# Partial sums and root of the second norm in PSUM, no mean subtraction in the third layer, and a whole first chunk

### Which function is being tuned?

```python
def _L2_conv_ref(x, mask, ln_g, ln_b, Wl, Wr, Wlg, Wrg, Wog, on_g, on_b, Wo):
    xn = _layernorm(x, ln_g, ln_b)
    m = mask[..., None]
    left = xn @ Wl * m * jax.nn.sigmoid(xn @ Wlg)
    right = xn @ Wr * m * jax.nn.sigmoid(xn @ Wrg)
    out_gate = jax.nn.sigmoid(xn @ Wog)
    out = jnp.einsum('bikd,bjkd->bijd', left, right)
    out = _layernorm(out, on_g, on_b) * out_gate
    return out @ Wo
# the first and fourth layers: gate * (layernorm(product) @ W + bias)
# the second: product + sigmoid(product @ og) * (layernorm(product) @ op + bias)
x = x + _L0_conv_ref(_gn(x), ...)   # then _L1, _L2, _L3 in the same way
```

### What was edited?

The first chunk is one piece: VectorE scales one half, ScalarE the other. The group norm's root is written in fused steps, with the scale and bias ahead of its last factor. VectorE masks two of sixteen half chunks (13 and 15) in place of one. Some partial sums of the second norm and its reciprocal root lie in PSUM in place of SBUF (in the layers where GpSimd normalizes chunks, the second half of the root is written to SBUF as well). In the third layer the mean is no longer subtracted: a matrix w_last that centres and scales is applied to the transposed chunk in a projection of its own, before gate and output projection. Three of eight output gates are projected before the product in place of one; where the second norm's chunks were all normalized first, only three are now, but for the second layer. The output weights of the first layer are copied by ScalarE.

```diff
-EARLY_GATES = 1
+EARLY_GATES = 3
...
-PIECES = [(0, 0, BL // 2), (0, BL // 2, BL)] + [(t, 0, BL) for t in range(1, T)]
...
+MASKED_BY_DVE = (13, 15)
...
-            return (2, 3) * (T // 2) if GATE_FROM_PRODUCT[l] else (2, 3, 2, 3, 6, 7, 2, 3)
...
+            return (2, 3) * (T // 2) if GATE_FROM_PRODUCT[l] else (2, 0, 1, 2, 6, 7, 2, 6)
+
+        def parts_bank(l):
+
+            bank = ps[:, 0 if GATE_FROM_PRODUCT[l] else 3]
+            return [bank[:, N * n:N * (n + 1)] for n in (1, 2, 3)]
+
+        def rs2_bank(l):
+
+            return None if GATE_FROM_PRODUCT[l] else ps[:, 3, 0:N]
...
+                    for n in range(2 * T):
+                        if n in MASKED_BY_DVE:
+                            continue
...
-                for t in range(T if GATE_FIRST[l] else 0):
-                    pool.wait_ge(s_mean2, 1)
-                    i = slice(IC * t, IC * (t + 1))
-                    pool.tensor_tensor(z2[:, i], product[:, i], mean2[:, i].unsqueeze(2).broadcast_to([P, IC, C]),
-                                       ALU.subtract).then_inc(s_centred, 1)
-
...
-                        pool.wait_ge(s_rs2, 2 * (l + 1))
+                        pool.wait_ge(s_rs2_pool, sum(n > 0 for n in POOL_NORMS[:l + 1]))
...
+                    first = CH // 2 if p == 0 else 0
+                    if p == 0:
...
+                    act.activation(xg[:, p % 2, first:], chunk(xT, p)[:, first:], ACT.Identity, bias=gbias[:],
                                    scale=gscale[:]).then_inc(s_xg, 1)
...
+                    act.activation(w_last[:], in_ps[:, 2, 0:P], ACT.Copy).then_inc(s_w_last, 1)
...
-                for t in range(early):
+                    if t == T - 2 and early:
+                        output_gate(0)
+                    if t + 4 < T:
+                        square(t + 4)
+                    if t + 2 < T:
+                        high_part(t + 2)
+
+                for t in range(1, early):
                     output_gate(t)
...
+                if l == 0:
+                    act.wait_ge(s_wps, 4)
+                    for k in range(LAYERS):
+                        if not GATE_FIRST[k]:
+                            act.activation(w_out[:, k].rearrange("p g c -> p (g c)"), pos_ps[:, 0, P * k:P * (k + 1)], ACT.Copy)
+                            last = act.activation(out_shift[:, k:k + 1], shift_ps[:, k:k + 1], ACT.Identity,
+                                                  bias=out_bias[:, k:k + 1])
+                    last.then_inc(s_wout, 1)
...
+                    if t >= 2:
+                        act.wait_ge(s_out, T * l + t - 1)
+                    act.activation(z2T[:, t % 2], pos_ps[:, t % 2], ACT.Copy).then_inc(s_z2T, 1)
...
-                    if GATE_FIRST[l]:
-                        last_projection(t)
+                    if GATE_FIRST[l] and t >= 1:
+                        last_projection(t - 1)
+                if GATE_FIRST[l]:
+                    last_projection(T - 1)
...
-                for n in range(ROOT_STEPS):
-                    after_last()
-                    root_step(n, gvar[:], [groot[:, k] for k in range(4)], gpow[:])
+                guess, term, step, step_scale, step_bias = (groot[:, k] for k in range(5))
                 after_last()
-                mark(vector.tensor_scalar(gscale[:], gpow[:], ROOT, None, ALU.mult))
-                vector.scalar_tensor_tensor(gbias[:], gmean[:], -ROOT, gpow[:], ALU.mult, ALU.mult).then_inc(s_gnorm, 1)
+                n = mark(vector.tensor_scalar(guess.bitcast(I32), gvar[:].bitcast(I32), -0.5, GUESS, ALU.mult, ALU.add))
+                mark(vector.tensor_scalar(gvar_b[:], gvar[:], STEP_B ** 2, None, ALU.mult))
+                vector.wait_ge(dve, n)
+                mark(vector.scalar_tensor_tensor(term, guess, guess, gvar[:], ALU.mult, ALU.mult))
+                after_last()
+                n = mark(vector.scalar_tensor_tensor(step, term, -STEP_A, guess, ALU.add, ALU.mult))
+                vector.wait_ge(dve, n)
+                n = mark(vector.scalar_tensor_tensor(term, step, step, gvar_b[:], ALU.mult, ALU.mult))
+                mark(vector.tensor_scalar(step_scale, step, ROOT, None, ALU.mult))
+                mark(vector.scalar_tensor_tensor(step_bias, gmean[:], -ROOT, step, ALU.mult, ALU.mult))
+                vector.wait_ge(dve, n)
+                mark(vector.scalar_tensor_tensor(guess, term, -10.0 / 3.0, term, ALU.add, ALU.mult))
+                after_last()
+                mark(vector.scalar_tensor_tensor(gscale[:], guess, 5.0, step_scale, ALU.add, ALU.mult))
+                vector.scalar_tensor_tensor(gbias[:], guess, 5.0, step_bias, ALU.add, ALU.mult).then_inc(s_gnorm, 1)
                 vector.wait_ge(dve, done[0])
                 vector.wait_ge(s_gnorm, l + 1)
-                vector.tensor_scalar(xg[:, 0, 0:N * blocks(0)], piece(xT, 0), gscale[:], gbias[:], ALU.mult,
+                vector.tensor_scalar(xg[:, 0, 0:CH // 2], xT[:, 0:CH // 2], gscale[:], gbias[:], ALU.mult,
                                      ALU.add).then_inc(s_xg_first, 1)
...
-                for n in range(2, ROOT_STEPS):
+                for n in range(3, ROOT_STEPS):
                     deviation(0, n)
-                    deviation(1, n - 2)
+                    deviation(1, n - 3)
                 normalize(0)
+                deviation(1, 5)
+                channel_sums(2)
                 deviation(1, 6)
+                variance(2)
                 deviation(1, 7)
...
-                deviation(4, 1, 2)
+                def apply_mask(n):
+                    if l == 0:
+                        vector.wait_ge(s_mask, 16)
+                    vector.wait_ge(s_op, 2 * T * l + n + 1)
+                    half = operands[:, :, IH * n:IH * (n + 1)]
+                    vector.tensor_tensor(half, half, mask[:, l, IH * n:IH * (n + 1)].unsqueeze(1).broadcast_to([P, O, IH]),
+                                         ALU.mult).then_inc(s_masked, 1)
...
+                    if MASKED[l] and 2 * t + 1 in MASKED_BY_DVE:
+                        apply_mask(2 * t + 1)
...
-
-                    if l == 0:
-                        vector.wait_ge(s_mask, 16)
-                    vector.wait_ge(s_op, 2 * T * (l + 1))
-                    half = operands[:, :, N - IH:]
-                    vector.tensor_tensor(half, half, mask[:, l, N - IH:].unsqueeze(1).broadcast_to([P, O, IH]),
-                                         ALU.mult).then_inc(s_masked, 1)
-
...
+                in_psum = parts_bank(l)
...
-                sums(0, 2, 0)
-                n = sums(2, 4, 1)
-                squares(3, 0)
+                sums(0, 2, in_psum[0])
+                n = sums(2, 4, part[:, 0, 0])
+                squares(3, in_psum[2])
                 vector.wait_ge(dve, n)
-                add(sums2[:, 0, 0], part[:, 0, 0], part[:, 0, 1])
-                n = sums(4, NB - PE_SUMS, 2)
-                squares(6, 1)
+                add(in_psum[1], part[:, 0, 0], in_psum[0])
+                n = sums(4, NB - PE_SUMS, part[:, 0, 1])
+                squares(6, part[:, 1, 0])
                 vector.wait_ge(dve, n)
-                n = add(sums2[:, 0, 1], sums2[:, 0, 0], part[:, 0, 2])
-
+                n_sum = add(sums2[:, 0, 1], part[:, 0, 1], in_psum[1])
+                vector.wait_ge(s_part_sq, 3 * l + 2)
+                n_sq = add(in_psum[2], part[:, 1, 0], in_psum[2])
                 vector.wait_ge(s_sq2, (len(POOL_SQUARES) - 1) * (l + 1))
-                n_pool = mark(vector.tensor_reduce(part[:, 1, 3], sq2_sum[:, len(POOL_SQUARES) % 2],
-                                                   AX.X, ALU.add))
-                vector.wait_ge(s_part_sq, 3 * l + 2)
-                add(sums2[:, 1, 0], part[:, 1, 0], part[:, 1, 1])
-                squares(7, 2)
-                vector.wait_ge(dve, n_pool + 1)
-                n_sq = add(sums2[:, 1, 1], sums2[:, 1, 0], part[:, 1, 3])
-                vector.wait_ge(dve, n)
+                n_pool = mark(vector.tensor_reduce(part[:, 1, 1], sq2_sum[:, len(POOL_SQUARES) % 2], AX.X, ALU.add))
+                vector.wait_ge(dve, n_sum)
                 vector.wait_ge(s_prod_sum, l + 1)
-                n_total = add(sums2[:, 0, 0], sums2[:, 0, 1], sum_ps)
-                vector.wait_ge(dve, n_sq)
+                total, total_sq = (sums2[:, n, 0] for n in range(2))
+                n_total = add(total, sums2[:, 0, 1], sum_ps)
+                vector.wait_ge(dve, n_pool)
+                n_sq = add(total_sq, part[:, 1, 1], in_psum[2])
+                vector.wait_ge(dve, n_total)
+                n_mean = mark(vector.scalar_tensor_tensor(var2[:], total, -1.0 / C ** 2, total, ALU.mult, ALU.mult))
+                squares(7, part[:, 1, 2])
+                vector.wait_ge(dve, n_mean)
+                n_both = mark(vector.scalar_tensor_tensor(var2[:], total_sq, 1.0 / C, var2[:], ALU.mult, ALU.add))
+
+                halves = slice(0, N // 2), slice(N // 2, N)
```

(151 more changed lines are left out.)

129 lines of the change are left out of this document (45 added, 84 removed).

### Where does the old version spend its time?

How to read it: one execution, slowest core, us unless ns; L and a number is a source line. 1 busy time by engine, 2 the same in 40 slices (tenths; PEclk the granted TensorE clock), 3 DMA queues, 4 the chain that set the end, 5 groups by cost and what they waited for, 6 DMA issues and landing times.

```text
span 332.7 us, 4873 instructions
## 1 busy us (share of the span) xinstructions
PE 274.1 (82%) x1604; PEld 190.6 (57%) x1604; DVE 270.5 (81%) x777; ACT 182.2 (55%) x315; POOL 145.6 (44%) x128
## 2 busy tenths in 40 slices
PE   5798878999778977967997897897476779999984
PEld 2576665955346865935544676592342357769542
DVE  4679996799879994798587899579898689965984
ACT  1158654954058753963604775495254268658641
POOL 0303777637401677671740167767265000004376
PEclk9859999999999999997999999999589999999999
DMA  7400000000000000000000000000000000000005
GB/s 240 148 1 2 0 0 3 2 1 0 0 2 0 2 2 0 3 0 0 0 3 0 0 2 1 2 0 0 0 1 2 0 1 2 0 2 0 3 33 219
DMA packets 3050, 5.63 MB, mean 17 GB/s; under 512 B 465, under 2 KB 593, under 8 KB 3026
## 3 DMA queue, kind: packets, MB, share of 16 engines
q1 hardware_dynamic: 3026, 5.33, 4.6%
HBM read 3.23 MB, written 2.10 MB: 16 GB/s over the span
## 4 chain that ended last, share of the span: by engine, by line
DVE 57%; PE 28%; ACT 8%; issue 4%; DMA 2%; SPq 1%; DVEq 0%
DVE operands L627 8%; DVE zp L619 6%; PE ps L996 5%; DVE rs L595 5%; PE ps L889 4%; PE ps L987 4%; PE ps L945 3%; DVE bn L775 3%; PE ps L865 3%; DVE root L514 2%; PE ps L919 2%; DVE sums L708 2%; DVE part L700 2%; DVE operands L797 2%; DVE operands L766 2%
## 5 line engine op out<-in xcount | busy, mean ns | idle before, releaser
L328 POOL TENSOR_TENSOR operands<-operands,mask 128x512 f32<-128x512 f32 x45 | 57.1, 1285 | 67.0 <-DVE operands L627 42.8
L889 PE MATMUL ps<-w_operand,zT 64*128 64x256 f32 x512 | 66.1, 394 | 3.1 <-DVE operands L627 2.6
L889 PEld LDWEIGHTS ps<-w_operand,zT 64*128 64x128 f32 x512 | 50.4, 190 | 12.3 <-issue 9.6
L627 DVE TENSOR_TENSOR operands<-ps,sig 128x512 f32<-128x512 f32 x64 | 42.1, 683 | 11.2 <-ACT sig L390 11.2
L390 ACT ACTIVATE sig<-ps 128x512 f32<-128x512 f32 x64 | 38.1, 595 | 20.5 <-PE ps L889 20.5
L371 ACT ACTIVATE xg<-xT,gbias,gscale 128x512 f32<-128x512 f32 (+1 forms) x32 | 24.9, 779 | 35.3 <-DVE gbias L583 35.3
L358 POOL TENSOR_TENSOR xT<-xT,operands 128x512 f32<-128x512 f32 x28 | 35.7, 1297 | 17.2 <-ACT operands L468 12.9
L865 PE MATMUL ps<-const,xg 128*128 128x128 f32 x256 | 37.9, 297 | 4.9 <-ACT xg L371 2.5
L865 PEld LDWEIGHTS ps<-const,xg 128*128 128x128 f32 x256 | 33.2, 204 | 12.5 <-DVE xg L586 5.2
L987 PEld LDWEIGHTS ps<-const,operands 128*128 128x128 f32 x128 | 17.2, 157 | 30.7 <-issue 18.4
L873 PE MATMUL ps<-const,zp 128*128 128x128 f32 x128 | 22.0, 290 | 15.2 <-DVE zp L619 14.3
(11 more groups left out here) (102 smaller groups left out, 474.5 us busy)
## 6 DMA issues: line engine op xcount, KB each, us to landing
xT<-in_x SPq DMA_DIRECT2D x8, 256.0 KB, 4.5
out<-xT SPq DMA_DIRECT2D x8, 256.0 KB, 2.0
w_in_raw<-in_w_in SPq DMA_DIRECT2D x1, 320.0 KB, 5.2
w_out_raw<-in_w_out SPq DMA_DIRECT2D x1, 320.0 KB, 5.6
const<-in_const SPq DMA_DIRECT2D x1, 259.0 KB
mask<-in_mask SPq DMA_DIRECT2D x1, 192.0 KB, 5.3
vec<-in_vec SPq DMA_DIRECT2D x1, 10.5 KB
bias_row<-in_bias SPq DMA_DIRECT2D x1, 2.5 KB
```

The costliest lines, as they stand in the source:

```text
L328: pool.tensor_tensor(half, half, m, ALU.mult).then_inc(s_masked, 1)
L627: vector.tensor_tensor(to, half_of(h, 0), sig[:, h].rearrange("p b (o g) -> p b o g", g=G), ALU.mult).then_inc(s_op, 1)
L889: last = pe.matmul(to, z, w_operand[own, l], start=True, stop=True)
```

### How long did it take before?

| | |
|---|---|
| median of 3 runs | 335.95 us |
| the profiled execution | 334.49 us, span 332.7 us |
| busy PE, weight loads, DVE, ACT, POOL | 274.1, 190.6, 270.5, 182.2, 145.6 us |
| chain that ended last | DVE 57%, PE 28%, ACT 8%, issue 4%, DMA 2% |
| mean granted TensorE clock | 0.963 |

### What was predicted before the run?

VectorE was taken to bound most of each layer, slowed partly by GpSimd. Terms 7 - 1 + 3 + 0.8 + 4 + 2.4 + 3.2 - 1 = 18.4 us took 335.95 to 317.6; allowing for new waits, 319 us, range 312 to 327.

### Did it help?

Run time went down by 5.3%.

The kernel takes 317.94 us median (316.59 to 319.34, 4 runs) against 335.93 us beside it: ratio 0.9471, 95% interval 0.942 to 0.9522. The forecast was 319 us. The profiled execution, the fastest of the four, took 316.59 us, span 314.8 us, so the span fell by 17.9 us.

A forecast was written before the change was run, and what follows sets the result against it.

The forecast's parts named there:

- The third layer's mean subtraction on GpSimd: Third layer's second norm: removing it was to save about 1.7 us on each of four VectorE pairs, 7 us.
- operations with two sources in SBUF: Third layer, VectorE: pairs at 2.09 instead of 0.35 us, read as both sources in SBUF, waiting for GpSimd to end.
- The third layer's output: Third layer: a second projection per chunk, two matmuls of 0.62 us at most on TensorE, charged 1 us.
- The second layer's output: Second layer: 1 us gained from interleaving output work and projecting two more gates early.
- interleaving the output work and projecting gates early: Output work: 1.5 us gained in the first and last layer each, 1 us in the second, 4 us in all.
- The whole first chunk: Start of each layer: first projection no sooner, but nine small operations off VectorE, 0.8 us a layer, 3.2 us.
- The early gate: Two more gates projected early, counted with interleaving as a 4 us gain over first, second and last layers.
- the masks: Mask of one more block on VectorE, falling into idle time in the tail, charged 1 us in all.
- PSUM for sums and root: Second norm: partial sums and reciprocal root partly in PSUM; 0.7 us per layer taken for the sums, 3 us.
- The output weights: First layer: output weights go to ScalarE, gaining 0.8 us.
- The group norm: Group norm's root in each of four layers: about three 0.19 us steps leave the chain, 0.6 us each, 2.4 us.
- one term with 7 us: Third layer: without the mean subtraction, four slow VectorE pairs each regain about 1.7 us, on the path.

### Why was the prediction right, and which terms were mis-sized?

**The main cause.** The third layer's mean subtraction on GpSimd cost VectorE its speed, as forecast. With the eight subtractions put back the kernel took 326.56 us, 8.6 us more than the changed 317.94; with the same subtractions written to a buffer that nobody reads it took 328.55 us, and the third layer's stretch from product to next statistics was 44.76 us in place of 36.08 us, just as with the real ones (44.78 us). So the removal is worth 8.7 us by itself, the largest part of the 17.9 us by which the profiled span fell; the whole stretch, with the added projection in it, fell from 44.54 to 36.08 us. It isn't a wait for the result: pairs of small VectorE operations of 0.35 us took up to 2.09 us for exactly as long as GpSimd was busy. With the root's variables laid so that every step but one has a source in PSUM, the same GpSimd work cost only 2.0 us in that stretch, and only the step with both sources in SBUF was slow (1.21 us a pair). Of the 2.0 us, 1.2 us lie in the output part, where TensorE's clock was 0.93 in place of 1.00.

The forecast read the slow pairs as operations with two sources in SBUF. That was too narrow: two of the four slow pairs before the change are TENSOR_SCALAR, with one source, in SBUF (2.06 and 2.09 us a pair).

The Trainium skill's page "SBUF — State Buffer", section "Who interferes with whom", says: a VectorE instruction with two SBUF inputs contends with a GpSimd instruction that reads SBUF, and the one that comes second blocks fully. The traces agree: the step with two SBUF sources took 1.21 us a pair beside the subtractions, and steps with one source in PSUM 0.35 us. They also show one-source TENSOR_SCALAR pairs at 1.13 us beside the subtractions (0.32 us without them). By the same section such operations can enter modes that contend too.

**The third layer's output, forecast 1 us longer, came 0.9 us shorter.** The step that failed held the second projection alone against the stretch. Two effects met. With subtraction and second projection both in, the output part took 24.0 us at a mean granted clock of 0.87; before, 22.98 us at 0.86: 1.0 us more, as forecast for the projection, though more gates are projected ahead of this part as well and the projection was not tried alone. But removing the subtraction left TensorE idle for 1.3 us ahead of the transposes (7.1 us before, 8.1 us with it put back), and its clock did not fall. The transposes, in the changed kernel and with the subtraction back:
```profile
223.80 1.16 PE L987 MATMUL ps<-const,operands 128*128 128x128 f32 x8 [1.32 <-DVE operands L759]
233.44 1.94 PE L1002 MATMUL ps<-const,operands 128*128 128x128 f32 x8 [8.13 <-DVE operands L774]
```
TensorE's windows (start and end, us, busy, granted clock) over the third layer's output part, in the changed kernel:
```profile
223.00:245.00 22.00, 20.79 (x70) 1.00 0.00 1
```
and with the subtraction back:
```profile
232.60:256.60 24.00, 23.12 (x70) 0.87 0.00 1
```
So the removal is worth 6.8 us up to the first normalized chunk and 1.9 us behind it. The Trainium skill's page "TensorE: Matmul & The Clock Gate", section "What's actually happening", gives the clock two states, 1.2 GHz after idling and 2.4 GHz when busy. The traces agree on the two levels, with 0.50 of full speed over the first 5 us of the second layer's output part and 1.00 over the third layer's.

**The second layer's output, forecast 1 us shorter, came 1.2 us longer.** The forecast gave this layer a share of the gain from interleaving the output work and projecting gates early, but the change does neither there. VectorE normalizes all eight chunks first in both kernels, in 4.89 us before and 4.90 us after, and no gate is projected before the product. So the gain had nothing behind it. The loss came with the clock. TensorE's windows over that output part and over its first 5 us, before:
```profile
150.90:172.80 21.90, 21.15 (x78) 0.92 0.01 1
150.90:155.90 5.00, 4.25 (x19) 0.66 0.00 0
```
and after:
```profile
145.00:168.00 23.00, 22.25 (x78) 0.87 0.00 1
145.00:150.00 5.00, 4.25 (x13) 0.50 0.00 0
```
The second chunk's gate shows where it is lost, first before, then after (2.54 us of waiting in place of 1.38; from there on the two timelines keep the same distances):
```profile
157.85 0.75 DVE L797 SCALAR_TENSOR_TENSOR operands<-ps,out_shift,gateT 128x512 f32<-128x512 f32 x1 [1.38 <-ACT gateT L395]
153.11 0.75 DVE L788 SCALAR_TENSOR_TENSOR operands<-ps,out_shift,gateT 128x512 f32<-128x512 f32 x1 [2.54 <-ACT gateT L388]
```
Both parts come after an idle time of TensorE, 4.50 us before and 4.01 us after. In five other executions with this part as in the changed kernel, a clock of 0.50 over the first 5 us went with 22.9 and 23.0 us for the part, and 0.66 to 0.68 with 22.1 to 22.4 us. So most of the loss is how long the low clock happened to last. At 0.66 to 0.68 the part was still 0.2 to 0.5 us longer than the 21.89 us before, and why stays open.

**The whole first chunk was mis-sized.** Forecast at 0.8 us a layer by counting nine small operations. With the two pieces and their order of operations put back and all else kept, bias to product took 1.34 and 1.49 us longer in the third and fourth layers, where the granted clock was 1.00 in both kernels, and the kernel took 325.07 us. In the first layer the clock's spread hides the effect: 43.71 us with pieces, 41.20 to 44.30 us without. The first operands do come hardly sooner: 9.7 us after the bias against 10.1 us in the fourth layer. The gain is behind them: with pieces VectorE carries four roots, two of them for half chunks, before the steady pace begins, and waits for a square in between; that reading of the two timelines is argued, the price is measured.

**The early gate, priced as a gain only, costs in the tail, and the masks, priced at 1 us, cost nothing.** In the third layer the last chunk's first operands start 2.13 us after the operands ahead of them, before 1.77 us:
```profile
204.13 0.69 DVE L624 TENSOR_TENSOR operands<-ps,sig 128x512 f32<-128x512 f32 x1 [0.17 <-ACT sig L383]
204.86 1.01 DVE L665 TENSOR_TENSOR operands<-operands,mask 128x512 f32<-128x512 f32 x1
206.26 0.69 DVE L624 TENSOR_TENSOR operands<-ps,sig 128x512 f32<-128x512 f32 x1 [0.40 <-ACT sig L383]
```
In the second layer, which has the same new mask but no early gate, it is 1.78 us in both kernels; in the fourth, which has the early gate but no mask, 2.13 us against 1.78. The mask's 1.0 us fits the idle time; a gate projected and taken between the last two chunks adds 0.36 us. That is why bias to product fell by only 1.03 and 1.19 us in the third and fourth layers where the whole chunk is worth 1.34 and 1.49. The gate's cost is read from the traces and was not tried alone.

**PSUM for sums and root** was right in kind: back in SBUF, the kernel took 324.22 us, and the touched stages 4.6 us more. Of the 0.7 us a layer forecast for the sums, 0.35 to 0.55 us is the place. Another 1.6 us are in the output parts of the first and fourth layers, where VectorE normalizes chunks beside GpSimd (three chunks in 3.59 us against 1.87 us); that is most of the 2.5 us by which these two parts fell, where the forecast had 3 us for interleaving and early gates. The remaining 1.25 us came in the third layer's output part with a clock of 0.93 in place of 1.00.

**The output weights**, forecast at 0.8 us, fit: before, their copies and shifts held VectorE for 0.79 us between the first layer's last sum and its root, and from product to the first normalized chunk the first layer gained 1.09 us, the fourth 0.30 us. They were not tried alone.

**The group norm** was forecast at 0.6 us a layer and gave 0.45 to 0.53 us: three steps left the chain, but the two fused steps that multiply by the variance last 0.22 us each, in place of 0.16.

That the total came out 1.1 us from the forecast is partly luck, as these errors cancel: bias to product (whole chunk and masks) gave 2.5 us more than forecast, the second norm, output parts and group norm 1.3, 0.8 and 0.5 us less. In the 2.5 us is the first layer's 1.4 us at a clock of 0.96 against 0.88. "Faster" rested on one term with 7 us that the traces had already shown.

### What carries over to other kernels?

Look in the timeline for VectorE operations of one shape with two durations; if the long ones lie within GpSimd's work, GpSimd's time is charged to VectorE. Two ways out showed here: drop the GpSimd work where TensorE can do it (a constant matrix that centres and scales, about 1 us), or give each VectorE operation a source in PSUM. A third, moving GpSimd's work away from VectorE's chains, was not tried. Then read TensorE's idle time ahead of the next stage: where it was 1.3 us in place of 8.1 us, the next stage was 1.9 us shorter.

### What was not expected of the hardware?

- Small operations suffer more in proportion than large ones. Beside eight subtractions that nothing reads, three pairs of the root took 2.06 to 2.09 us each, near two of GpSimd's 1.03 us steps (8.24 us by eight), where a pair's own time is 0.35 us. Three chunks of 128x512 beside GpSimd's normalizing took 3.59 us in place of 1.87 us.
- GpSimd isn't slowed as much: eight subtractions took 8.24 us beside the slow root and 8.10 us beside the one fed from PSUM. Beside large operations it is: its three chunks in the first layer took 4.34 us before, when VectorE read both sources from SBUF, and 3.06 us after.
- One PSUM source is enough. Operations that read one source from PSUM and one from SBUF kept 0.35 us a pair beside a busy GpSimd.
- The clock of one stretch varies between executions without any change of work: over the first 6 us behind the first layer's bias it was 0.72 in the changed kernel's profile and 0.50 with the sums in SBUF, and bias to product there took 41.2 and 44.3 us. Medians of kernels that differ by less than 3 us need the stage read beside them.
